# Softmax's maximum subtracted on TensorE instead of VectorE in two stages of a decoder kernel

### What is the reference?

```python
scores = jnp.einsum('bhqd,bhkd->bhqk', qh, kh) * scale
attn = jax.nn.softmax(scores, axis=-1)
ctx = jnp.einsum('bhqk,bhkd->bhqd', attn, vh)
...
att = jnp.where(causal, att, jnp.asarray(-jnp.inf, att.dtype))
att = jax.nn.softmax(att, axis=-1)
```

### What does the change do?

In stages A and C DVE only takes the maximum, now rounded to bf16. A new step of PE, `shift0` or `shift1`, adds minus the maximum to the scores in PSUM: a bf16 matmul with a negated identity as weights and the maximum, repeated 64 times for each head, as moving data. The matmuls of the scores leave their accumulation open for it. ACT's exponential waits for this matmul and reads the bank instead of `big`. In `TIMES` the new steps get places on PE just ahead of `turn0`; everything else keeps its place.

```diff
-    "shift": {PH_A: seq(3, "max0", "shifted0", "max1", "shifted1"), PH_B: seq(1, "max0", "max1"),
-              PH_C: seq(2, "max0", "shifted0", "max1", "shifted1")},
+    "shift": {PH_A: seq(3, "max0", "max1"), PH_B: seq(1, "max0", "max1"), PH_C: seq(2, "max0", "max1")},
...
-        ("turn1", 0, dict(pe=11.950, act=17.043)), ("shift0", 0, dict(dve=12.200)), ("shift1", 0, dict(dve=13.113)),
+        ("turn1", 0, dict(pe=11.950, act=17.043)), ("shift0", 0, dict(dve=12.200, pe=11.814)), ("shift1", 0, dict(dve=13.113, pe=11.824)),
...
-        ("weigh", 1, dict(pe=36.025, dve=40.023)), ("shift0", 1, dict(dve=36.866)), ("shift1", 1, dict(dve=36.978)),
+        ("weigh", 1, dict(pe=36.025, dve=40.023)), ("shift0", 1, dict(dve=36.866, pe=32.170)), ("shift1", 1, dict(dve=36.978, pe=32.180)),
...
+            link(nc.gpsimd.tensor_scalar(minus_bf[:, :], ident[:, :], -1.0, None, ALU.mult))
...
-                        act.wait_ge(S["shift"][t], at("shift", use, "shifted" + n))
-                    nc.scalar.activation(P_(t)[:, mine], P_(t)[:, mine], ACT.Exp,
+                        act.wait_ge(S["att_ps"][t], at("att_ps", use, "low" + n))
+                    nc.scalar.activation(P_(t)[:, mine], P_(t)[:, mine] if quantised else
+                                         (lo if n == "0" else hi)(t)[:, 0:half], ACT.Exp,
                                          scale=1.0 if quantised else float(C // heads) ** -0.5)\
...
-                                                        start=not aw["causal"], stop=True, skip_group_check=True)
+                                                        start=side == 0 and not aw["causal"], stop=phase == PH_B,
+                                                        skip_group_check=True)
...
+                if name in ("shift0", "shift1"):
+
+                    n = int(name[-1])
+                    hh = heads // 2
+                    pe.wait_ge(S["shift"][t], at("shift", use, f"max{n}"))
+                    nc.tensor.matmul(bank[2 * t + n][:, 0:hh * T], minus_bf[:, :],
+                                     rmax_bf[:, t, n * hh:(n + 1) * hh].unsqueeze(2).broadcast_to([P, hh, T]),
+                                     start=False, stop=True, skip_group_check=True).then_inc(S["att_ps"][t], 1)
...
-                        nc.vector.tensor_reduce(most, ps, AX.X, ALU.max).then_inc(S["shift"][t], 1)
-                        v.wait_ge(S["shift"][t], at("shift", use, f"max{n}"))
-                        nc.vector.tensor_tensor(mine, ps, most.unsqueeze(2).broadcast_to([P, hh, T]), ALU.subtract)\
+                        nc.vector.tensor_reduce(rmax_bf[:, t, n * hh:(n + 1) * hh], ps, AX.X, ALU.max)\
                             .then_inc(S["shift"][t], 1)
```

More of the change, by code:

```diff
@@ L60 @@
     "ctx_T": {PH_A: seq(1), PH_C: seq(1)},
-    "att_ps": {PH_A: seq(3, "k", "proj", "side", "scores", "pT0", "pT1", "o"), PH_Q: seq(1, "proj"),
+    "att_ps": {PH_A: seq(3, "k", "proj", "side", "scores", "low0", "low1", "pT0", "pT1", "o"), PH_Q: seq(1, "proj"),
                PH_B: seq(1, "proj", "side", "scores", "pT0", "pT1", "o"),
-               PH_C: seq(1, "k", "proj", "side", "scores", "pT0", "pT1", "o")
-               + [(1, e) for e in ("proj", "side", "scores", "pT0", "pT1", "o")]},
+               PH_C: seq(1, "k", "proj", "side", "scores", "low0", "low1", "pT0", "pT1", "o")
+               + [(1, e) for e in ("proj", "side", "scores", "low0", "low1", "pT0", "pT1", "o")]},
     "qk": {PH_A: seq(3), PH_C: seq(1)},
@@ L175 @@
         ("project", 2, dict(pe=45.602, act=49.899)), ("own", 2, dict(dve=48.279)), ("scores", 2, dict(pe=49.024)),
-        ("turn0", 2, dict(pe=51.959, act=57.704)), ("shift0", 2, dict(dve=54.745)),
-        ("softmax0", 2, dict(act=56.062)), ("shift1", 2, dict(dve=57.444)),
+        ("turn0", 2, dict(pe=51.959, act=57.704)), ("shift0", 2, dict(dve=54.745, pe=51.939)),
+        ("softmax0", 2, dict(act=56.062)), ("shift1", 2, dict(dve=57.444, pe=51.949)),
         ("turn1", 2, dict(pe=58.035, act=63.655)), ("weigh", 2, dict(pe=59.671, dve=64.518)),
@@ L206 @@
         ("stats", 0, dict(dve=25.896, pool=31.370)), ("project", 0, dict(pe=30.493, act=28.298)),
-        ("own", 0, dict(dve=29.509)), ("shift0", 0, dict(dve=30.275)), ("shift1", 0, dict(dve=31.771)),
+        ("own", 0, dict(dve=29.509)), ("shift0", 0, dict(dve=30.275, pe=39.066)), ("shift1", 0, dict(dve=31.771, pe=39.076)),
         ("scores", 0, dict(pe=31.881)), ("norm", 0, dict(pool=32.896)), ("softmax0", 0, dict(act=34.280)),
@@ L213 @@
         ("norm", 1, dict(pool=50.148)), ("rope", 0, dict(dve=50.465)), ("own", 1, dict(dve=53.704)),
-        ("softmax0", 1, dict(act=54.047)), ("shift0", 1, dict(dve=56.207)), ("shift1", 1, dict(dve=56.443)),
+        ("softmax0", 1, dict(act=54.047)), ("shift0", 1, dict(dve=56.207, pe=59.620)), ("shift1", 1, dict(dve=56.443, pe=59.630)),
         ("scores", 1, dict(pe=57.442)), ("softmax1", 1, dict(act=58.857)),
@@ L308, in decoder_kernel @@
         ident_bf = sb("ident_bf", [P, P], BF16)
+        minus_bf = sb("minus_bf", [P, P], BF16)
         ones_bf = sb("ones_bf", [P, P], BF16)
@@ L354, in decoder_kernel @@
         rmax = sb("rmax", [P, G, 16])
+        rmax_bf = sb("rmax_bf", [P, G, 16], BF16)
         rsum = sb("rsum", [P, G, 16])
```

### What did one profiled run look like?

The page is one execution under the profiler, slowest core; times in us unless marked ns, Lnnn a source line. Parts: engine busy times, 40 slices in busy tenths (PEclk is TensorE's granted clock), DMA queues, the critical chain, the costliest instruction groups (busy, mean ns, idle before and its releaser), DMA issues.

```text
span 1943.9 us, 47584 instructions
## 1 busy us (share of the span) xinstructions
PE 1579.1 (81%) x15822; PEld 1156.7 (60%) x15822; DVE 1320.5 (68%) x3794; ACT 918.6 (47%) x2463; POOL 1030.5 (53%) x1978
## 2 busy tenths in 40 slices
PE   4998988888797984785774888858988989998498
PEld 2666656666565663664553565635656666666398
DVE  3686767676676754332556999967788787775476
ACT  3564645555454641662114777734354454443232
POOL 4454656555565644786553444413455555543476
PEclk9996978787787965897555555557689797776599
DMA  7000000000000001233210000000000000000221
GB/s 185 5 13 11 22 16 18 16 19 15 16 15 16 19 9 30 77 87 87 65 53 2 1 0 0 1 15 9 9 18 19 14 21 19 19 8 7 59 70 51
DMA packets 78882, 55.23 MB, mean 28 GB/s; under 512 B 17504, under 2 KB 74464, under 8 KB 78240
## 3 DMA queue, kind: packets, MB, share of 16 engines
q1 hardware_dynamic: 69696, 37.45, 7.3%
q0 software_dynamic: 7040, 15.56, 2.3%
q10 hardware_dynamic: 2016, 0.35, 0.1%
HBM read 31.45 MB, written 21.86 MB: 27 GB/s over the span
## 4 chain that ended last, share of the span: by engine, by line
PE 53%; POOL 16%; issue 12%; DVE 10%; ACT 4%; DMA 2%; SPq 1%; POOLq 0%; DVEq 0%; ACTq 0%
PE bank L1045 11%; PE bank L1069 10%; PE bank L1059 9%; PE bank L994 4%; PE bank L1138 3%; POOL scratch_out L721 3%; POOL rstd L636 3%; PE bank L1078 2%; PE bank L987 2%; PE bank L1017 2%; PE bank L1197 2%; POOL h L642 2%; PE bank L1147 2%; PE bank L1018 2%; DVE rmax L1313 1%
## 5 line engine op out<-in xcount | busy, mean ns | idle before, releaser
L633 POOL TENSOR_TENSOR veps<-mv,eps 128x1 f32<-128x1 f32 (+1 forms) x256 | 50.1, 196 | 556.2 <-DVE mv L1281 548.1
L1059 PE MATMUL bank<-ident,big 128*128 128x128 f32 x1408 | 278.2, 341 | 33.0 <-ACT big L867 30.3
L1069 PEld LDWEIGHTS bank<-vb,big 128*64 128x64 f32 x5632 | 234.9, 172 | 78.2 <-issue 45.1
L1313 DVE TENSOR_REDUCE rmax<-bank 128x8 f32<-128x512 f32 (+1 forms) x320 | 202.2, 632 | 112.0 <-PE bank L1045 110.3
L1069 PE MATMUL bank<-vb,big 128*64 128x18 f32 (+1 forms) x5632 | 256.0, 239 | 23.6 <-ACT big L876 12.7
L876 ACT ACTIVATE big<-bank 128x512 f32<-128x512 f32 (+1 forms) x384 | 209.1, 559 | 119.9 <-PE bank L1059 116.6
L1045 PE MATMUL bank<-kown,qk 32*64 32x256 f32 (+1 forms) x2560 | 233.7, 440 | 25.1 <-DVE kown L1297 6.3
L867 ACT ACTIVATE big<-big 128x512 f32<-128x512 f32 (+1 forms) x384 | 224.7, 589 | 45.6 <-DVE big L1315 40.7
L1059 PEld LDWEIGHTS bank<-ident,big 128*128 128x128 f32 x1408 | 208.3, 177 | 62.5 <-ACT big L867 46.3
L1315 DVE TENSOR_TENSOR big<-bank,rmax 128x512 f32<-128x512 f32 (+1 forms) x320 | 204.2, 638 | 11.0
L636 POOL TENSOR_TENSOR rstd<-veps,minus_half 128x1 f32<-128x1 f32 (+1 forms) x256 | 159.3, 622 | 20.1
(11 more groups left out here) (271 smaller groups left out, 3547.7 us busy)
## 6 DMA issues: line engine op xcount, KB each, us to landing
slot_rows<-scratch_rows SPq DMA_DIRECT2D x72, 65.0 KB
slot_rows<-scratch_rows SPq DMA_DIRECT2D x36, 128.5 KB
ctxin<-in_ctx SPq DMA_DIRECT2D x64, 64.0 KB, 1.9
scratch_mid<-xres SPq DMA_DIRECT2D x64, 64.0 KB, 1.6
xin<-scratch_mid SPq DMA_DIRECT2D x64, 64.0 KB, 1.8
big<-scratch_out SPq DMA_DIRECT2D x64, 64.0 KB, 1.9
w_f_w<-in_f_w SPq DMA_DIRECT2D x3, 1024.0 KB, 7.4
xin<-in_x SPq DMA_DIRECT2D x32, 64.0 KB, 2.0
```

What stands on the lines that cost most here:

```text
L1059: last = nc.tensor.transpose(bank[2 * t + n][:, c * P:(c + 1) * P], P_(t)[:, j * P:(j + 1) * P], ident[:, :])
L1069: last = nc.tensor.matmul(lo(t)[64 * b:64 * b + 64, j * W:(j + 1) * W], PT(t)[:, j * P + 64 * b:j * P + 64 * b + 64], vb[:, b, j], start=T ...
L1313: nc.vector.tensor_reduce(most, ps, AX.X, ALU.max).then_inc(S["shift"][t], 1)
```

### What were the times without the change?

| | |
|---|---|
| median of 3 runs | 1937.98 us |
| profiled execution: time, span | 1945.82 us, 1943.9 us |
| busy PE / DVE / ACT / POOL | 1579.1 / 1320.5 / 918.6 / 1030.5 us (81 / 68 / 47 / 53%) |
| chain that ended last | PE 53%, POOL 16%, issue 12%, DVE 10%, ACT 4% |
| mean granted clock of PE | 0.748 of full speed |

### What was expected?

The prediction took PE to carry the time in stages A and C. It summed 1938 + 108 (columns) + 70 (waits) - 40 (back from DVE) to about 2076 us, and predicted 2075 us, range 1985 to 2180.

### What happened to the run time?

Slower: a run takes 4.4% more time than it did.

The changed kernel takes 2019.64 us (median of four runs, 2013.4 to 2035.61) beside 1936.07 us (four runs, 1929.64 to 1946.95): ratio 1.0438, 95% interval 1.0358 to 1.0519. The profiled execution took 2013.4 us, span 2011.4 us.

The account below looks back on a forecast made before the run.

Parts of the forecast that it names:

- The added columns: Stages A and C: 160 pairs of 128x512 bf16 matmuls added to PE, at clocks 0.84 and 0.70, cost about 108 us.
- The stand behind the subtraction: Directly ahead of turn0, PE waits for the exponential some 0.45 us or more, 160 times: about 70 us.
- At most 40 us were to come back from DVE: Stages A and C: of 204.2 us of DVE subtractions removed, little ends a PE wait; at most 40 us return.
- Stages A and C were taken alike: PE was said to carry the time in both: busy 609.6 of 700 us and 541.3 of 630 us.
- The strongest way to the other side: DVE's delays pace the order, 204 us less on DVE shortens waits, kernel near 1890 us; over 1% faster given 0.10.

### Why was the prediction right in its total and wrong in its terms?

The main cause of the 83.6 us is the place of the new step in PE's fixed order. PE has to pass the subtraction in the middle of the chain maximum, subtraction, exponential, transposes, and right behind it stand the transposes that need the exponential. Moving only these steps to earlier places on PE, with all work of the change kept, brought the kernel from 2019.6 to 1934.7 us, a ratio of 1.0004 (0.9956 to 1.0052) to the kernel before the change. The other way round, the old kernel with nothing but a four-column step of PE at these places, which waits for DVE's subtraction and which the exponential has to wait for, took 2328.6 us. This chain is longer than that of the change by the subtraction, so the figure shows the direction and not the size.

The forecast was 2075 us, slower, in a range of 1985 to 2180 us; 2019.6 us was measured. The direction and the mechanism named for it, PE standing behind the subtraction, hold. That the sum came out near is luck, as its terms err against each other:

- *The added columns were put at 108 us.* This step failed. Matmuls of the same shape and number, of zeros, added to the old kernel ahead of the scores made it faster: ratio 0.987 (0.978 to 0.996). The time per matmul was right: at the fast clock a tile of stage A took 18.21 instead of 16.76 us, 1.45 us more for three pairs put at 0.52 us each. What was missing is that the clock itself answers: it rose from 0.82 to 0.90 in stage A and from 0.75 to 0.88 in stage C. The shape was misread in part: all pairs were counted with 512 columns, but half of the 128 matmuls in stage C have 256.
- *The stand behind the subtraction was put at 70 us, 0.45 us each.* As waiting time this was about right: one such wait is 0.47 us at the fast clock, and in the profiles PE waited 52.9 us for the exponential at the transposes, where it was 30.3 us before, and 37.8 us for the maxima ahead of its new step. The price of the order as a whole was mis-sized: from the old kernel with the columns alone (ratio 0.987) to a kernel with the new order and a subtraction kept on DVE (2140.9 us, ratio 1.1145) it is about 247 us. The clock is in that, 0.90 to 0.84 in stage A and 0.88 to 0.66 in stage C, and so are slower instructions of POOL, which came with the kept subtraction.
- *At most 40 us were to come back from DVE.* This step is in doubt for stage C. A subtraction of the same shape put back on DVE, with a result that nobody needs, made the changed kernel 121 us slower (2019.6 to 2140.9 us): stage C went from 485 to 614 us, stage A stayed (842 and 841 us). But it read from SBUF where the old one read from PSUM, and POOL's normalisation in stage C went from 799 to 924 ns, so the 121 us need not be DVE's load alone.
- *Stages A and C were taken alike.* In the profiles stage A grew by 100 us and stage C shrank by 31 us. With the change in stage A alone the kernel took 2039.3 us, a ratio of 1.059 (1.052 to 1.067) beside 1.044 (1.036 to 1.052), which points the same way. The stretch that the prediction read for stage C also held part of stage B, at half clock.
- *The strongest way to the other side was that DVE's delays pace the order.* For the whole kernel that did not come about; stage C did get shorter, but how much of that is DVE's was not separated.

Together, by the ratios on 1936 us: -25 us for the columns, +247 us for the order, -137 us for taking the kept subtraction away, which is +85 us. (By the medians, of two sets of runs, the last is 121 us.) The three lead step by step from the old kernel to the changed one, so they add up to the measured difference whatever their sizes, and the sum confirms none of them.

What stays open is how stage C's gain splits. At the fast clock its tile is longer with the change (13.73 us from mask to mask, 1615.63 to 1629.36, against 12.71 to 13.16 us before), so the 31 us come from the higher clock; whether the columns, the evener waits or the relieved DVE hold it up in the changed kernel was not separated. Open too is why, with the steps placed earlier, stage A still took 785 us beside 742 us in the old kernel.

### What carries over to other kernels?

When work moves to another engine, its place in that engine's order can cost more than its duration: before moving it, look at what stands directly behind it there, and put work of other tiles between the step and the first instruction that needs its product. Exposed waits on TensorE were paid twice here, in the wait and in the clock: the four-column step in the old kernel gave stage A 59 us more idle time and 164 us more busy time, at a clock of 0.65 for 0.82. So sum such a change by stages and at the clock of each. An engine's saved time is worth what the stage makes of it: giving DVE back its subtractions in stage A changed nothing there (842 and 841 us), although the change had taken 126 us of busy time off it. And a stand-in for removed work should read and write where the old work did: the one here read from SBUF instead of PSUM, and POOL's instructions got slower with it.

### What did the runs show of the hardware that was not expected?

Extra columns raised TensorE's granted clock enough to make a kernel faster: 320 more matmuls, mean clock of the span 0.75 before and 0.81 after, ratio of the times 0.987 (0.978 to 0.996). The Trainium skill, page "TensorE: Matmul & The Clock Gate", Part 1, says that "the default state is throttled, and activity releases the throttle". The traces agree: the clock was 0.65 in stage A where the new order came without columns, and 0.90 where columns came without the new order. Columns alone don't decide it, as stage C had them in the new order with DVE kept busy and ran at 0.66.

The clock also fell without a long idle time. In stage C of the kernel before, PE's timeline goes from the fast to the slow level behind a handful of short waits:

```profile
1563.53 0.33 PE L1075 MATMUL bank<-ident,o 128*128 128x128 f32 x1 [0.68 <-DVE o L1322]
...
1567.33 0.33 PE L987 MATMUL bank<-ident,h 128*128 128x128 f32 x1 [0.43 <-POOL h L642]
1568.02 0.49 PE L1017 MATMUL bank<-ctxT,w_x_wk 128*128 128x128 f32 x2 [0.37 <-ACT hT L809]
...
1569.34 0.48 PE L987 MATMUL bank<-ident,h 128*128 128x128 f32 x1 [0.22 <-POOL h L642]
1569.61 1.06 PE L1059 MATMUL bank<-ident,big 128*128 128x128 f32 x4
```

None of the waits is over 0.7 us, and the four transposes at the end take 1.06 us where they take 0.60 us at the fast level. Waits of 0.27 to 0.52 us between 1541 and 1559 us had left the clock at the fast level, so which of them matter stays open. With the change this stage keeps the fast level for six stretches of 60 us on end (clock 1.00 from 1460 to 1820 us), with waits of 0.36 to 0.52 us that come at the same places in every tile:

```profile
1606.55 0.66 PE L1071 MATMUL bank<-ident,big 128*128 128x128 f32 x4 [0.47 <-ACT big L869]
...
1612.80 0.44 PE L1071 MATMUL bank<-ident,big 128*128 128x128 f32 x2 [0.36 <-ACT big L869]
```
